# Four expert tiles per step beside the neighbour sum instead of three, and three parts' experts at earlier steps

### Which function is being tuned?

```python
edge_index = jnp.stack([src, dst])
xn = _layernorm(x, axis=-1)
x = x + _L0_gnn_ref(xn, ...) + _L0_mix_ref(xn[None], ...)[0]   # two gcn_conv; linear attention and an MLP
x = x + _L0_ffn_ref(_layernorm(x, axis=-1)[None], ...)[0]

# gcn_conv: sums over edges
msg = h[s] * norm[:, None]
out = jax.ops.segment_sum(msg, d, num_segments=num_nodes)

# _L0_ffn_ref: E, H, K = 8, 512, 2
gate_scores = x @ Wg + bg
_, idx = jax.lax.top_k(gate_scores, K)
mask = jax.nn.one_hot(idx, E, dtype=x.dtype).sum(axis=-2)
h = jax.nn.gelu(jnp.einsum('td,edh->teh', xf, W1) + b1[None], approximate=False)
y = jnp.einsum('teh,ehd->ted', h, W2) + b2[None]
out = jnp.einsum('ted,te->td', y, mf)
```

### Which lines change?

It has two parts. The distance between two expert tiles ahead of step 108 becomes 4 slots, where it was 5 slots with one more at the end of each step; from 108 on it stays 5. The last three parts' experts may start at steps 95, 107 and 115 instead of 99, 111 and 122. By this schedule the six parts' tiles take steps 42 to 56, 64 to 77, 83 to 95, 95 to 104, 107 to 116.75, and 116.75 to 124.25. Before, they took 42 to 60.7, 64 to 81.3, 83 to 99, 99 to 110.8, 111 to 121, and 122 to 129.5.

```diff
-EXPERTS_AT = [42, 64, 83, 99, 111, 122]
+EXPERTS_AT = [42, 64, 83, 95, 107, 115]
...
-                at += 5
-                if at % k.EPT == 15 and at < STREAMED_TO * k.EPT:
-                    at += 1
+                at += 4 if at < STREAMED_TO * k.EPT else 5
```

### What did one profiled run look like?

How to read it: one execution, slowest core, us unless ns; L and a number is a source line. 1 busy time by engine, 2 the same in 40 slices (tenths; PEclk the granted TensorE clock), 3 DMA queues, 4 the chain that set the end, 5 groups by cost and what they waited for, 6 DMA issues and landing times. The chain is left out here.

```text
span 5181.8 us, 65499 instructions
## 1 busy us (share of the span) xinstructions
PE 3716.0 (72%) x20724; PEld 3222.9 (62%) x20724; DVE 1847.2 (36%) x5362; ACT 1466.2 (28%) x3684; POOL 3721.5 (72%) x3855
## 2 busy tenths in 40 slices
PE   5877787666676666665677764488768867787896
PEld 4666676555555555554556543387658767677786
DVE  6632223444444444442444321123212312222443
ACT  2531111222222222221222200044324423333332
POOL 1137777777777777776777777777777777777786
PEclk7878887666666666665666655599869878888998
DMA  3433333332323333233233223366636655666886
GB/s 107 125 100 105 109 105 88 89 87 85 91 85 89 87 87 89 85 91 103 80 89 93 82 73 91 105 182 191 181 116 190 195 150 174 188 177 189 236 219 178
DMA packets 494615, 646.32 MB, mean 125 GB/s; under 512 B 130888, under 2 KB 403559, under 8 KB 493895
## 3 DMA queue, kind: packets, MB, share of 16 engines
q1 hardware_dynamic: 336580, 372.13, 24.2%
q0 software_dynamic: 157696, 269.98, 19.1%
HBM read 474.54 MB, written 166.74 MB: 124 GB/s over the span
## 5 line engine op out<-in xcount | busy, mean ns | idle before, releaser
L651 POOL DMA_INDIRECT gathered_rows<-g_table,idx x3328 | 3164.7, 951 | 1019.6 <-issue 1012.8
L670 PE MATMUL bank<-onehot,gathered_rows 128*128 128x80 f32 x6656 | 1559.6, 344 | 1197.9 <-DMA gathered_rows<-g_table,idx 1168.9
L670 PEld LDWEIGHTS bank<-onehot,gathered_rows 128*128 128x128 f32 x6656 | 1266.1, 244 | 1543.3 <-DMA gathered_rows<-g_table,idx 989.8
L714 DVE TENSOR_TENSOR aggT<-aggT,bank 128x80 f32 x416 | 98.9, 238 | 1191.1 <-PE bank L670 1181.6
L1780 PE MATMUL bank<-nodes,aggT 128*125 x1984 | 507.2, 401 | 20.9 <-ACT aggT L1833 13.7
L1780 PEld LDWEIGHTS bank<-nodes,aggT 128*125 128x125 f32 x1984 | 374.3, 199 | 74.4 <-issue 25.0
L1833 ACT ACTIVATE aggT<-bank,work 128x125 f32<-128x125 f32 x992 | 280.8, 369 | 374.8 <-PE bank L1795 314.2
L1795 PE MATMUL bank<-work,aggT 128*128 128x125 f32 x1984 | 293.8, 310 | 35.7 <-ACT aggT L1833 35.4
L1946 POOL DMA_INDIRECT onehot<-expert_out_rows,slots x200 | 257.3, 1286 | 77.2 <-issue 56.6
L691 DVE TENSOR_TENSOR onehot<-bank,dstT 128x1280 f32<-128x1280 f32 x208 | 308.4, 1483 | 0.2 <-issue 0.2
L1795 PEld LDWEIGHTS bank<-work,aggT 128*128 128x128 f32 x1984 | 281.4, 225 | 40.5 <-issue 38.0
(11 more groups left out here) (185 smaller groups left out, 4894.4 us busy)
## 6 DMA issues: line engine op xcount, KB each, us to landing
gathered_rows<-g_table,idx POOLq DMA_INDIRECT x3328, 2.5
aggT<-in_ffn_W SPq DMA_DIRECT2D x100, 512.0 KB
nodes<-in_ffn_W SPq DMA_DIRECT2D x91, 512.0 KB
expert_in_rows<-zeros SPq DMA_DIRECT2D x124, 250.0 KB
work<-expert_in_rows SPq DMA_DIRECT2D x124, 224.0 KB
expert_out_rows<-aggT SPq DMA_DIRECT2D x124, 224.0 KB
xnT_tiles<-gathered_rows SPq DMA_DIRECT2D x50, 250.0 KB, 3.0
more<-xnT_tiles SPq DMA_DIRECT2D x100, 125.0 KB, 2.1
```

The source lines that it names most:

```text
L651: nc.gpsimd.indirect_dma_start(self.rows[:, k, :], None, table, bass.IndirectOffsetOnAxis(ap=idx[par][:, e:e + 1], axis=0)).then_inc(got[k ...
L670: mm = nc.tensor.matmul(window[w][:, 0:SPAN], self.rows[:, k, :], onehot[par][:, e, :], start=(e % WIN == 0), stop=(e % WIN == WIN - 1))
```

### How long did it take before?

| | |
|---|---|
| time, median of 3 runs | 5168.74 us (5159.77 to 5170.03) |
| time of the profiled execution | 5183.51 us |
| its span | 5181.8 us |
| mean granted TensorE clock | 0.747 |
| TensorE busy | 3716.0 us (72%) |
| GpSimd busy | 3721.5 us (72%) |
| VectorE busy | 1847.2 us (36%) |
| ScalarE busy | 1466.2 us (28%) |
| gathers of the neighbour sums (L651) | 3328, 951 ns each |
| combine gathers (L1946) | 200, 1286 ns each |

### What happened to the run time?

The edit hardly moved the run time (-0.17%).

The changed kernel takes 5164.77 us (median of 20 runs, 5157.85 to 5178.27), the kernel before 5171.48 us (median of 20 runs beside them, 5159.77 to 5180.12). The ratio is 0.9983, with an interval of 0.9976 to 0.9991: about 9 us faster.

A forecast was written before the change was run, and what follows sets the result against it. GpSimd was taken to pace the second neighbour sum and to run nearly level with TensorE in the drain. From 5168.7 us, 36 gained in the drain and 20 lost in the sum gave about 5153 us, range 5108 to 5195.

The forecast's parts named there:

- the frame: Second neighbour sum and drain: GpSimd paces the sum, its gathers run nearly level with TensorE's tiles in the drain.
- the expected gain of 16 us: Whole kernel: 36 us gained in the drain against 20 us lost in the sum, from 5168.7 to about 5153 us.
- a chance of 0.19: Whole kernel: chance given to a time within 0.2% of before, beside faster 0.55 and slower 0.26.
- The rival of longer steps: Neighbour sum: four tiles wait as a chain, 28 steps of 21.8 us lose 56 us, about 5190 us; slower overall 0.26.
- the drain, 36 us forecast: Steps after the sum: 19 us from combines ending earlier plus most of 17.3 us of expert-row waits, about 36 us gained.
- 19 us for a schedule of the combines that ends 1.5 steps earlier: Drain: last combine moves from step 132.5 to 131, at eight gathers or 12.6 us a step.
- most of the 17.3 us of waits for expert rows: Drain: most of GpSimd's 17.3 us wait should go, since the experts now end well before the combines.
- the neighbour sum, 20 us lost forecast: Second neighbour sum: TensorE becomes the slower engine in steps of four tiles, 20 us lost.
- 28 full steps lengthened by 0.7 us each: Neighbour sum: about 28 of 48 four-tile steps lengthen; the other 20 hold scatters that lengthen them on GpSimd anyway.
- 20.1 us of TensorE: Neighbour sum, per step at full clock: four tiles take 15.0 us and TensorE's other work 5.1 us.
- 19.8 us for a step: Neighbour sum: GpSimd's time for a step of 16 gathers, from 81 gathers in 100 us.
- this doesn't free the end: Drain: 21 of 77 tiles move ahead, but combines keep two pairs a step, so the last moves only from 132.5 to 131.

### Why was the prediction right, and where its steps were not?

The forecast was 5153 us in a range of 5108 to 5195, faster with a chance of 0.55. The kernel took 5164.77 us beside 5171.48 before, ratio 0.9983 (0.9976 to 0.9991). Direction and range held, and the frame did: GpSimd paces the end, and a gain in the drain (the steps behind the neighbour sum) is partly paid for in the sum. But the expected gain of 16 us was 9 by the ratio and 6.7 by the medians, a change of under 0.2%, to which the prediction gave a chance of 0.19. That the total came this near is in part luck: it had some 12 us too much on the side of the gain and 6 too much on the side of the loss. The rival of longer steps (21.8 us at a clock that stays at 0.93) didn't come: from 3400 to 3600 us TensorE's clock was 1.00, and such steps took 20.0 us.

**Main cause.** The time is gained at one stop of GpSimd. Before its gathers of the last part's results (the combines) it waited 13.65 us for the last part's expert rows, and now it doesn't. With only the last part's experts put back to step 122 the stop was there again (13.43 us) and the time went from 5164.77 to 5176.9 us. With only the new start steps, and three tiles a step as before, the stop was 5.3 us and the kernel was already 8.4 us faster than before.

**Counted twice: the drain, 36 us forecast, 23.6 measured.** The prediction took 19 us for a schedule of the combines that ends 1.5 steps earlier, and then most of the 17.3 us of waits for expert rows. These are one thing. GpSimd makes 200 gathers in the drain with either schedule, at about 1.57 us each; the steps that fell out held none, they were the gap in which it stood waiting. By the schedule they are also only 1.2 steps: the first combine of the last part moves from step 130.2 to 129.0. The new start steps alone move it by as much, and the drain became 10.3 us shorter by that, and not 19. Right would have been the 17.3 us alone. They fell by 14.6, and the other 9 us are shorter waits for scatter rows and VectorE and slightly faster gathers, which the prediction hadn't counted.

**Near in amount by luck, wrong on the mechanism: the neighbour sum, 20 us lost forecast, 13.7 measured.** The prediction had 28 full steps lengthened by 0.7 us each, since four tiles would need 20.1 us of TensorE and its waits besides. No such step was longer: they start 20.0 us apart before and after, with TensorE busy 98.4 us of 100 at a clock of 1.00. The 20.1 us were about right. What was wrong is what they were set against: 19.8 us for a step, from 81 gathers in 100 us, where the count takes in a gather cut by the edge, and waits for ScalarE added on top. Those waits shrank: from 3200 to 4700 us TensorE waited 50.7 us for ScalarE with three tiles a step and 23.7 us with four.

The Trainium skill, "Perfetto Trace Analysis", section "Identifying the Most-Contended Engine", warns that the matmul busy share is a poor measure of how near TensorE is to its roofline. This trace agrees in so far as the share rose from 88.0 to 98.4 us of 100 and the steps kept their 20.0 us; how near to its peak TensorE was, no run here measures.

**What the sum really paid.** TensorE had little slack left to catch up after the routing of a part. Its side of step 75 ended 17.4 us behind GpSimd's last gather, 9.5 before the change. SyncE, whose weight loads wait for TensorE, sent the row load of the next part's first scatter later, and GpSimd waited for it 6.5, 3.5 and 5.25 us at steps 76, 90 and 102. With these loads moved 16 slots ahead in SyncE's order the three steps lasted 32.0 us as before, while TensorE's lag stayed at 17.4 us, and the kernel took 5150.46 us. The size varies by execution: with the last part's experts put back to step 122, which leaves the program up to there as it was, the lag at step 75 was 13.2 us, the wait 2.8 us and the loss in the sum 8.8 us instead of 13.7. That the lag jumps because of the routing on VectorE was read from its place (it grows at the steps behind each routing, before the change too) and wasn't tried.

This is what the Trainium skill, "Perfetto Trace Analysis", section "Optimization Strategy", puts as a rule: find the gaps on the engine that limits, and make what they depend on start sooner. The runs agree, with 14.3 us for a load issued sooner and nothing computed faster.

**Moving tiles gave in the drain what it cost in the sum.** The change takes 21 of 77 expert tiles out of the drain, and the prediction said that this doesn't free the end. As a whole that held: with the starts alone, and not one tile moved, the kernel took 5162.49 us, and with the tiles moved as well 5164.77. In the traces its drain became 13.3 us shorter by the move (386.7 to 373.4) and its sum 17.4 us longer (2338.1 to 2355.5). With four tiles a step but the old starts, five tiles fewer stood behind the sum, and the kernel took 5183.52 us, 12.6 more than before. There the stop was 13.1 us, and GpSimd waited 13.9 us for VectorE in the drain, 3.3 before; where these last waits come from is open.

### What carries over to other kernels?

When an engine issues a fixed number of instructions to the end, count its stops, not the steps of a schedule: a shorter schedule and a wait that vanishes may be the same microseconds. Filling a second engine to 98% may leave the pace alone and still cost time, because that engine then has little slack to catch up; look for what a third engine issues in order behind waits on it. A load whose data is long ready may be moved up in that order, which was worth more here (14.3 us) than the change itself and left the drain as it was within 1.4 us.

### What was not expected of the hardware?

At 98.4% busy, from 3400 to 3500 and from 3900 to 4000 us, TensorE had a clock of 1.00 (2.4 GHz), and it had 0.50 (1.2 GHz) in the empty stretches that the denser tiles leave: 3700 to 3800 us was at 0.80 and 68.3 us busy before, and is at 0.50 and 37.75 us busy now. This is the stretch in the kernel before:

```profile
3700.00:3800.00 100.00, 68.33 (x368) 61.92 (x366) 18.43 (x53) 30.47 (x72) 77.15 (x76) 0.80 0.51 148
```

The mean clock of the span fell from 0.747 to 0.740 and the time fell too, since GpSimd paces those steps. The Trainium skill, "TensorE: Matmul & The Clock Gate", section "What's actually happening", says that the throttled state is the default and activity releases it; the trace agrees, with 0.50 at 37.75 us busy and 1.00 at 98.4.

TensorE's waits for ScalarE got shorter with more tiles. These are all of them (total, times, longest) from 3200 to 4700 us, with three tiles a step and then with four; why a denser schedule waits less wasn't tried.

```profile
PE bank L1795 <- ACT aggT L1833: 50.7, 26, 2.3
```

```profile
PE bank L1793 <- ACT aggT L1831: 12.4, 39, 0.3
PE bank L1778 <- ACT aggT L1831: 11.3, 4, 3.3
```
